# Rows of the experts' weights padded from 2048 to 2080 elements in the kernel's input

## The diff under test

Each partition row of an expert in the input `wx` had 4096 float32 elements: 2048 of w1, then 2048 of w2. Now each half is followed by 32 elements of zero that no DMA reads. The cast's source is therefore 256 pieces of 2048 elements with gaps of 32; its destination, the number of casts and the bytes cast stay as they were.

```diff
-    wx = din("wx", [NE * 128, 4096])
+    wx = din("wx", [NE * 128, 2 * 2080])
...
-    wx3 = wx.rearrange("(e p) (a n) -> e p a n", p=128, a=2)
+    wx3 = wx.rearrange("(e p) (a n) -> e p a n", p=128, a=2)[:, :, :, 0:2048]
     wbf3 = wbf.rearrange("(e p) (a n) -> e p a n", p=128, a=2)
...
     a = w1.reshape(NE, 8, 128, EH).transpose(0, 2, 1, 3).reshape(NE, 128, 8 * EH)
     b = w2.reshape(NE, 2, 128, D).transpose(0, 2, 1, 3).reshape(NE, 128, 2 * D)
-    return np.ascontiguousarray(np.concatenate([a, b], axis=2).reshape(NE * 128, 4096))
+    rows = np.zeros((NE * 128, 2, 2080), np.float32)
+    rows[:, 0, 0:2048] = a.reshape(NE * 128, 2048)
+    rows[:, 1, 0:2048] = b.reshape(NE * 128, 2048)
+    return rows.reshape(NE * 128, 2 * 2080)
```

## What the kernel has to compute

```python
x = x + layernorm(gla(layernorm(x)))        # gated linear attention, 8 heads, DK 128, DV 256
x = x + layernorm(ffn(layernorm(x)))

def gla(x):                                  # state runs over the sequence
    q, k, v = x @ Wq, (x @ Wk) * DK ** -0.5, x @ Wv
    alpha = sigmoid((x @ Wg + bg) / 16)
    state = alpha * state + k (outer) v ; out = q . state        # per token
    return (out * sigmoid(x @ Wog)) @ Wo

def ffn(x):                                  # 64 experts of width 256, the best 8 per token
    tw, ti = top_k(softmax(x @ rw + rb), 8); tw /= tw.sum()
    routed = sum over e of cw[e] * (silu(x @ w1[e] + b1[e]) @ w2[e] + b2[e])
    shared = sum over 2 of silu(x @ sw1 + sb1) @ sw2 + sb2       # width 2048
    return routed + shared
```

## Baseline

| what | value |
|---|---|
| time, median of 3 | 3698.39 us (3678.88 to 3710.89) |
| span of the profiled execution, slowest core | 3642.5 us |
| spans of the eight cores | 3501.3 to 3642.5 us |
| its PE, DVE, ACT, POOL busy | 61%, 31%, 26%, 21% of the span |
| casts `wbf<-wx`: issued | 13.4 to 997.6 us, 64 of them |
| median from issue to landing of a cast | 40.0 us |
| Wo (4096 KB, cast from float32 on the same queue), issue to landing | 35.6 us |
| first and last slab matmul of the own stage (L441) | 699.4 and 1540.3 us |
| last store of the own stage issued | 1599.0 us |

### One profiled run, no edit

The page is one execution under the profiler, slowest core; times in us unless marked ns, Lnnn a source line. Parts: engine busy times, 40 slices in busy tenths (PEclk is TensorE's granted clock), DMA queues, the critical chain, the costliest instruction groups (busy, mean ns, idle before and its releaser), DMA issues.

```text
span 3642.5 us, 45306 instructions; the slowest of 8 cores (3501.3 to 3642.5 us)
## 1 busy us (share of the span) xinstructions
PE 2213.4 (61%) x15361; PEld 1415.7 (39%) x15568; DVE 1127.0 (31%) x2275; ACT 930.9 (26%) x1660; POOL 772.3 (21%) x805
## 2 busy tenths in 40 slices
PE   4714279812169989934781185555766667886763
PEld 2302145501146666623440053333444445653441
DVE  3311145200013333323321202222323323445666
ACT  3200122200124544412430022222322223431110
POOL 1000000000000000001016602333333334534443
PEclk9857589955679999976895597777877878998887
DMA  9999931599963343355200117988888886567776
GB/s 184 137 121 122 120 101 49 93 124 122 121 134 105 118 144 111 111 97 121 67 24 7 43 56 217 277 267 269 288 288 286 301 292 219 194 220 209 248 253 190
DMA packets 175842, 587.34 MB, mean 161 GB/s; under 512 B 37538, under 2 KB 58914, under 8 KB 161158
## 3 DMA queue, kind: packets, MB, share of 16 engines
q0 software_dynamic: 95600, 303.51, 40.9%
q1 hardware_dynamic: 77718, 272.53, 22.5%
q10 hardware_dynamic: 2304, 8.39, 0.6%
HBM read 587.12 MB, written 236.13 MB: 226 GB/s over the span
## 4 chain that ended last, share of the span: by engine, by line
PE 40%; DMA 23%; another core or an unknown queue 17%; DVE 8%; issue 7%; ACT 3%; SPq 1%; DVEq 0%; ACTq 0%; POOLq 0%; POOL 0%
DMA wr<-wbf,widx 15%; PE pb L744 6%; PE pb L392 5%; DVE sacc L1133 4%; PE pb L759 4%; PE pb L441 4%; PE pb L694 4%; PE pb L715 3%; PE pb L545 3%; PE pb L431 3%; PE pb L379 3%; DMA sacc<-ys 3%; DMA wst<-wstd 2%; DMA x1b<-x_sp 1%
## 5 line engine op out<-in xcount | busy, mean ns | idle before, releaser
L744 PE MATMUL pb<-xT,wr 128*128 128x256 bf16 x2032 | 327.4, 330 | 349.1 <-DMA wr<-wbf,widx 323.7
L1119 DVE COPY ysb<-pb 128x512 f32<-128x512 f32 x381 | 242.6, 685 | 623.5 <-PE pb L759 619.3
L744 PEld LDWEIGHTS pb<-xT,wr 128*128 128x128 bf16 x2032 | 227.9, 116 | 421.2 <-issue 361.6
L441 PE MATMUL pb<-xTb,wst 128*128 128x256 bf16 x1536 | 201.2, 292 | 282.1 <-DMA wst<-wstd 279.8
L694 PE MATMUL pb<-x1ln_fm,sw_sb 128*128 128x256 bf16 x2048 | 252.7, 281 | 193.9 <-ACT hsh L1414 98.0
L715 PE MATMUL pb<-sw_sb,hsh 128*128 128x512 bf16 x969 | 260.4, 425 | 131.8 <-DVE sacc L1143 124.6
L694 PEld LDWEIGHTS pb<-x1ln_fm,sw_sb 128*128 128x128 bf16 x2048 | 194.9, 100 | 251.4 <-issue 210.7
L441 PEld LDWEIGHTS pb<-xTb,wst 128*128 128x128 bf16 x1536 | 156.5, 104 | 314.7 <-issue 288.8
L1615 POOL DMA_INDIRECT xg<-x1s,xtok x254 | 253.7, 999 | 84.0 <-issue 84.0
L1606 POOL DMA_INDIRECT wr<-wbf,widx x127 | 126.5, 996 | 667.3 <-PE pb L759 605.1
L759 PE MATMUL pb<-wr,hT 128*128 128x512 bf16 x953 | 255.7, 415 | 4.0 <-issue 0.9
(11 more groups left out here) (186 smaller groups left out, 2901.5 us busy)
## 6 DMA issues: line engine op xcount, KB each, us to landing
yslot<-ysb SPq DMA_DIRECT2D x127, 1024.0 KB
wbf<-wx POOLq DMA_DIRECT2D x64, 1024.0 KB, 40.0
wst<-wstd SPq DMA_DIRECT2D x96, 512.0 KB, 5.1
xin<-x_pre SPq DMA_DIRECT2D x24, 1024.0 KB, 14.8
sw_sb<-sw POOLq DMA_DIRECT2D x16, 1024.0 KB, 26.5
xin<-x_own SPq DMA_DIRECT2D x8, 1024.0 KB, 7.2
xres<-x_own SPq DMA_DIRECT2D x16, 512.0 KB, 5.9
x_sp<-y_sb SPq DMA_DIRECT2D x16, 512.0 KB, 4.7
```

Source lines behind the costliest of these rows:

```text
L441: mm = t.matmul(bank[:, j * 256:(j + 1) * 256], wst[i % NWS][:, kc, j * 128:(j + 1) * 128], xTb[(NPP + S) % 3][:, kc, :], start=(kc == 0), ...
L744: mm = t.matmul(pb[2 + b % 2][:, hc * BT:(hc + 1) * BT], wr[b % NWR][:, kc * EH + hc * 128:kc * EH + hc * 128 + 128], xT[b % 2][:, kc, :], ...
L1119: v.tensor_copy(ysb[b % 2][:, q // 2, (q % 2) * 512:(q % 2) * 512 + 512], pb[4 + q][:, :]).then_inc(b_ye, 1)
```

## A guess before measuring

The prediction took the DMA engines to bound the kernel while casts run. It took 265 us off the prefix and 60 off the own stage, 325 us in sum, for 3373 us, within 3230 to 3480.

## Timing with the edit

The edit saved 7.3% of the run time.

The kernel takes 3436.61 us with the change (median of 4 runs, 3419.09 to 3566.80) against 3704.64 us before (median of 4, 3678.88 to 3724.89). The ratio is 0.9268 with a 95% interval of 0.9111 to 0.9425: by that ratio some 271 us less. In some executions of a kernel one die runs slower than the other; the ratios given with an interval leave these executions out, while the medians, and the ratios without an interval, hold them, which moves none of these ratios by more than 0.005. The profiled execution spans 3417.5 us, 225 us less than the one before. That one, at 3642.5 us, was shorter than all four timed executions before, so the traces account for 225 of the 271 us; where the rest lies isn't shown.

The account below looks back on a forecast made before the run.

Parts of the forecast that it names:

- largest term: Prefix: nearly all of the 292.6 us wait for xin goes, taken as 265 us off.
- The DMA engines bound the kernel while casts run: Prefix and own stage: full DMA engines leave TensorE busy 27 and 25 us of 100; waits are 292.6 and 264.7 us.
- A cast is cut into 256 packets of 4 KB: Casts: the padding cuts each into 256 packets of 4 KB, 0.57 us each, at the same rate.
- An xin load then takes: Prefix: a load takes 11 us instead of about 55, below some 16 us of work on its chunks; 265 us off.
- The own stage gains 60 us: Own stage: slab stall of about 170 us instead of 265, less some 35 us for Wo; 60 us off.
- Wo costs 35 us: Own stage: Wo waits behind the first half of the casts, which the shortened prefix no longer outlasts; some 35 us more.
- Nothing is given back later: After the own stage: the casts end far ahead of their use, so no gain is lost.
- The other side: Prefix and own stage: small packets cost fixed time, casts fall to half rate and stretch both; 3760 us, slower 0.03.
- The sum of 325 us: Whole kernel: 265 us off in the prefix and 60 us off in the own stage.
- the prefix term: Prefix: 265 us off, from nearly all of the 292.6 us wait for xin.

## Review

### Why the prediction was right in direction and range, and wrong in its largest term

The main cause of the measured gain is this. In the kernel before, up to four casts (DMAs in the background that copy one expert's weights each from float32 to bf16) stood in GpSimd's DMA queue and filled the 16 DMA engines with packets of 32 KB, 4.65 us each. SyncE's loads of `xin`, the input of two chunks of the prefix over earlier tokens, and of the weight slabs of the own stage, the attention over the core's own tokens, go through the same engines in packets of 4 KB (median 0.17 us, mean 0.31), and only some 1.4 of them got through for each cast packet. A load of `xin` took some 56 us to pass and, as it mostly stood behind the one before it, landed 109 us after its issue (median at 200 to 300 us), and VectorE and TensorE waited. The padding breaks the rows apart, so that a cast is moved in packets of 4 KB, 0.57 us each, and SyncE's 4 KB packets wait for short ones. VectorE's wait for `xin` fell from 292.6 to 113.7 us and TensorE's for slabs from 279.8 to 196.9 us over the whole run. That it is the size, and not the place of the bytes, was shown twice: with the same padding but rows moved together, in packets of 16.6 KB, the kernel took 3622.67 us against 3685.89 before; without padding, but with two DMAs for each cast and packets of 4 KB, it took 3379.63 us against 3690.51. In between, packets of 8 KB gave 3538.15 us against 3685.89. And that the size counts only while a backlog of casts stands was shown by one cast outstanding instead of four: 3299.32 us with packets of 32 KB, against 3685.89, and 3290.42 us with the change, against 3690.51.

Point by point:

- *The DMA engines bound the kernel while casts run, and starve the others.* Right. In the stretch from 300 to 400 us SyncE's queue went from 1.79 to 7.50 MB at a DMA share of 0.98 to 1.00, and TensorE from 27 to 83 us busy.
- *A cast is cut into 256 packets of 4 KB, at 0.57 us each, at the same rate per byte.* Right: a mean of 0.569 us at 200 to 300 us. The packets of the kernel before were 314 of 32 KB and 4.64 us each, where the prediction counted 318 and got 4.6 us.
- *An xin load then takes 16 x (0.57 / 1.4 + 0.3) = 11 us, below the some 16 us of work on its two chunks, so 265 us of the 292.6 us go.* This step failed. Loads took 20.7 us, 113.7 us of the wait stayed, and the prefix became 173 us shorter. Three things were wrong. First, the time of a load. The same sum gave 55 us for the kernel before, near the 56 us in which one load passed there (the 109 us to its landing include the load ahead of it). But its 1.4 SyncE packets for each cast packet belonged to packets of 32 KB. With packets of 4 KB it is one for one while loads are in flight (DMA view of the kernel after, 225 to 280 us; 1077 and 1024 of these packets have 4 KB):

```profile
q0 software_dynamic: 1145, 4.41, 66.1%
q1 hardware_dynamic: 1087, 4.19, 32.1%
```

  At means of 0.54 and 0.27 us that makes 16 x (0.54 + 0.27) = 13.0 us, and the packets of the loads issued at 145.1, 219.7 and 294.9 us passed in 13.2 to 13.8 us. Before its first packet started, each of the three had stood 5.5 to 5.9 us in the queue with no other load before it, a time that the sum left out; without casts, at 475 to 520 us of the kernel before, it was 1.0 us. What these 6 us consist of was not followed up. Second, not all of the 292.6 us were due to the casts' packets. VectorE's waits for `xin` from 0 to 130 us, while GpSimd's queue also loads the projection weights, before and after:

```profile
DVE lst L812 <- DMA xin<-x_pre: 38.9, 4, 21.0
DVE lst L812 <- DMA xin<-x_pre: 43.0, 5, 24.2
```

  The change gained nothing there. After 130 us the wait fell from 253.7 to 70.7 us. Third, the 16 us were an average. The kernel takes the pairs of chunks in groups of four, in quick sequence, and then sums up. VectorE's timeline of the kernel before, in the stretch without casts, has the four pairs 8 to 9 us apart:

```profile
505.44 2.46 DVE L812 BATCH_NORM_STATS2 lst<-xin 128x6 f32<-128x512 f32 x4
...
513.64 2.46 DVE L812 BATCH_NORM_STATS2 lst<-xin 128x6 f32<-128x512 f32 x4
...
522.55 2.46 DVE L812 BATCH_NORM_STATS2 lst<-xin 128x6 f32<-128x512 f32 x4
...
530.76 2.46 DVE L812 BATCH_NORM_STATS2 lst<-xin 128x6 f32<-128x512 f32 x4
```

  and the same line in the kernel after, with casts:

```profile
213.31 2.46 DVE L812 BATCH_NORM_STATS2 lst<-xin 128x6 f32<-128x512 f32 x4
...
221.51 2.46 DVE L812 BATCH_NORM_STATS2 lst<-xin 128x6 f32<-128x512 f32 x4
...
240.60 2.47 DVE L812 BATCH_NORM_STATS2 lst<-xin 128x6 f32<-128x512 f32 x4 [10.45 <-DMA xin<-x_pre]
...
253.66 2.47 DVE L812 BATCH_NORM_STATS2 lst<-xin 128x6 f32<-128x512 f32 x4 [5.77 <-DMA xin<-x_pre]
```

  The two buffers feed the first two pairs of a group; the third and fourth wait for a load that needs 20 us where the work allows 8. Even 11 us would not have hidden: with one cast outstanding of 32 KB packets the loads landed in 13.6 us, and 19 us of wait stayed after 130 us.
- *The own stage gains 60 us: the slab wait falls from 265 to 170 us, and Wo costs 35 us because it waits behind the first half of the casts.* The size was right, at 53 us, but partly by luck, as two parts missed and made up for each other. TensorE's slab wait fell by 83 us, near the 95 forecast. Wo cost nothing: the last cast of the first half was issued at 496.6 us, Wo at 510.8 us, it landed 69.9 us later, and its first matmul came at 679.5 us. In place of it, TensorE's slab matmuls took 223.0 instead of 201.2 us; why, and where the rest of the difference lies, was not followed up.
- *Nothing is given back later, as the casts end far ahead of their use.* Right: the last cast was issued at 969.9 us, the first gather from the copy came at 1866.9 us, and from the last Wo matmul to the end both profiled executions took 2050 to 2051 us.
- *The other side, that small packets cost a fixed time and halve the casts' rate.* It didn't happen: 0.569 us for 4 KB is nearly the rate of 4.65 us for 32 KB. The casts moved 7.81 instead of 10.29 MB in 100 us only because others took 32% of the engines.

The sum of 325 us was thus 54 us above the 271 us measured, and the prefix term alone was 92 us too large by the two traces, which differ by 225 us.

### What to carry to other kernels

Look at the largest packets of a bulk transfer in the background, not only at its bytes: where the DMA view shows few large packets beside a queue of small ones that compute waits for, either break the large rows (padding, or a DMA for each part) or keep the background queue short. Here the second was the better: one cast outstanding instead of four cost 19 us at the end of the casts (last issue at 1016.5 instead of 997.6 us), which nobody waited for, and took 0.895 of the time without touching the data. To know whether a load hides, compare its landing with the shortest distance between two uses, not with the average.

### What the runs showed of the hardware that was not expected

- A DMA from DRAM to DRAM whose rows run together was moved in 32 pieces of 32 KB, although the source was written as 128 rows of two halves; a padded row length gave 64 pieces of 16.6 KB. These pieces are four whole rows of 4096 elements and two of 4160; what decides on their size isn't shown.
- Cast packets from 4 to 32 KB had nearly the same rate: 0.569, 1.107, 2.316 and 4.647 us for 4, 8, 16.6 and 32 KB (means at 200 to 300 us), with four casts outstanding and the engines full.
- SyncE's 4 KB packets and the casts' took turns one for one with cast packets of 4 KB (1024 to 1077) and 8 KB (1117 to 1134), and more than one for one with 16.6 KB (692 to 590) and 32 KB (443 to 311).
- With four casts outstanding a load that had SyncE's queue to itself waited some 6 us (4.5 to 6.3) for its first packet, with cast packets of 4, 8, 16.6 and 32 KB alike (5.7, 5.8, 5.8 and 5.9 us for the load issued at 139 to 145 us); without casts it was 1.0 us.
- With one cast outstanding a packet of 32 KB took 3.83 us instead of 4.65 at 200 to 300 us, and one of 4 KB 0.487 instead of 0.569, so a packet's time isn't fixed by its size. That the difference is the wait for other packets is likely, but wasn't tested.
- The same halves walked in another order (2 x 128 x 2048 elements instead of 256 x 2048) had 13,747 packets of 4 bytes beside 1678 of 4 KB in 100 us, and GpSimd's instruction took 1056 ns instead of 491.
